# Gathers of 128 rows in place of 125 in a four-layer graph network on one core

## The chip, the cores and the metric

The kernel runs on one core of one Trainium2 chip. The metric is the device time in microseconds (us) from the start to the end of one execution. A core has TensorE (PE), VectorE (DVE), ScalarE (ACT), GpSimd (POOL) and SyncE (SP), and 16 DMA engines that move data between HBM and the on-chip memory.

## The reference

Four graph layers follow each other, each added to its input and normalised over the 128 features (`_layernorm`). `x` has 100000 rows of 128 numbers, and there are 25000 edges (`src`, `dst`), sorted by `dst`. Cut to what matters:

```python
h_neigh = segment_sum(x[src], dst) / maximum(cnt, 1)
x = ln(x + concat([x, h_neigh]) @ W + b)                  # layer 0
x = ln(x + (x + A x + A A x + A A A x) / 4)               # layer 1, A: weighted sum over edges
x = ln(x + gcn(gcn(gcn(x))) propagated once more)         # layer 2, self loops included
w = mlp(radial_embedding(edge_weight))
x = ln(x + segment_sum(message(x[src], w, edge_attr), dst) @ W_out)   # layer 3
```

Every layer reads rows of a table by an index that comes from `src`: `x[src]`. These reads are the gathers. What lies between them is transposes, products with 128x128 weights, sums over runs of equal `dst` (done as a scan), and normalisations.

## The kernel before

The edges are cut into tiles of P = 125 rows. J = 4 such tiles stand side by side in one buffer ([125, 4, 128] numbers), so a buffer holds C = 500 edges, and there are two of each, A and B. A pass over k handles a pair, A and B, and 25 pairs (`PAIRS`) make a round. There are nine rounds, 0 to 8, after a setup of some 290 us in which masks and index columns are made; a part of round 0's gathers is issued within it.

Line 556 stands in `gather(dst, src, index, sm)` and issues J = 4 indirect DMAs, one for each of the four columns of the buffer; one of them reads 125 rows of 512 bytes at the 125 row numbers that stand in one column of the index tile `iw`. In round 0 a pair has 16 such instructions: `g_src` (by `src`) and `g_dst` (by `dst`) for A and for B, both out of `x`. In rounds 1 to 7 it has 8, `g_src` for A and B out of `table[r - 1]`, the table that the round before wrote. In round 8 it has 8 gathers out of `table[7]`, and 8 indirect scatters (line 635, `out_dram`) of 125 rows each into the result.

POOL works through its own list. Before it fills a buffer again it waits until PE has transposed the last content (semaphore `e_T`, in round 8 `xg_T`, in round 0 also `x_T`), and once a pair it copies the next index columns into the other `iw` (lines 565 and 567). The index is `src_i` in round 0, `slot_or_zero` in rounds 1 to 3 (a row of the table, or its one zero row, for edges whose source receives nothing) and `slot_or_local` from round 4 on.

```python
def gather(dst, src, index, sm):
    for j in range(J):
        pool.indirect_dma_start(
            out=dst[:, j, :], out_offset=None, in_=src,
            in_offset=bass.IndirectOffsetOnAxis(ap=index[:, j:j + 1], axis=0)
        ).then_inc(sm, 16)
```

PE then waits for all four landings (`got_src`), transposes the four tiles with `to_cols` (line 674) into a PSUM bank, and DVE sums over runs in `scan` (line 1493). Beside the edges, the rounds 0 to 6 carry the node rows: loads of `x_in`, transposes, the products of layers 0 and 2, their normalisations (lines 685, 807, 818, 1442, 981) and stores to the result. SP issues all plain loads and stores, on a queue of its own. At the start of a round POOL waits until the stores of the round before have landed (`put_e`).

`g_dst` has a second use: from round 3 on SP loads a table's own rows into it (`self_in[0]`), 125 rows as before.

Of the kernel before, what the change touches and what calls it, by code (L numbers as in the profile page):

```python
# [23 lines left out]
I32 = mybir.dt.int32  # L24
# [4 lines left out]
N, E, D = 100000, 25000, 128  # L29
P = 125  # L30
J = 4
# [47 lines left out]
def gnn_kernel(nc, a, out):  # L79
    with ExitStack() as ctx:  # L80
        def sb(name, shape, dt=F32):
            return ctx.enter_context(nc.sbuf_tensor(name, shape, dt))
# [4 lines left out]
        def dram(name, shape):  # L87
            return nc.dram_tensor(name, shape, F32, kind="Internal").ap()

        def pair_of(name, shape, dt=F32):  # L90
            return [sb(f"{name}_{b}", shape, dt) for b in range(2)]

        def pair_sem(name):
            return [sem(f"{name}_{b}") for b in range(2)]
# [3 lines left out]
        table = [dram(f"table{r}", (E + 1 if r < 3 else 2 * E, D)) for r in range(8)]  # L98
# [44 lines left out]
        centre = sb("centre", [NB, 1])  # L143
        eps_col = sb("eps_col", [128, 3])

        iw = pair_of("iw", [P, 4 * J], I32)
        g_src = pair_of("g_src", [P, J, D])
        g_dst = pair_of("g_dst", [P, J, D])
        x_in = pair_of("x_in", [P, J, D])
        xT = pair_of("xT", [128, C])  # L150
        z_sb = pair_of("z_sb", [P, J, D])
# [76 lines left out]
        got_src = pair_sem("got_src")  # L228
        got_dst = pair_sem("got_dst")
# [26 lines left out]
        def wait(eng, name, index, sep=False):  # L256

            if isinstance(index, int) and index < 0:
                return
            (wait_own if sep else lambda e, x, v: e.wait_ge(x, v))(eng, s[name], index + 1)  # L260
# [278 lines left out]
        def _(pool):  # L539
# [5 lines left out]
                      allow_small_or_imprecise_dtypes=True).then_inc(s["setup_pool"], 1)  # L545
            pool.iota(centre[:, :], pattern=[[0, 1]], base=0, channel_multiplier=-1,
                      allow_small_or_imprecise_dtypes=True).then_inc(s["setup_pool"], 1)
            pool.wait_ge(s["setup_pool"], 4)
            pool.affine_select(out=ident[:, :], in_=ident[:, :], compare_op=ALU.not_equal, fill=1.0,
                               base=0, pattern=[[-1, 128]], channel_multiplier=1  # L550
                               ).then_inc(s["setup_pool"], 1)
# [2 lines left out]
# [7 lines that stand above are left out]
            def indices(r, k, q):  # L561

                index = src_i if r == 0 else slot_or_zero if r < 4 else slot_or_local
                pair = bass.ds(k * 2 * J, 2 * J)
                pool.tensor_copy(iw[q][:, 0:2 * J], index[:, pair]).then_inc(s["idx"], 1)
                if r == 0:
                    pool.tensor_copy(iw[q][:, 2 * J:4 * J], dst_i[:, pair]).then_inc(s["idx"], 1)

            def indices_there(r, k):
                wait_own(pool, s["idx"], 2 * (k + 1) if r == 0 else (r + 1) * PAIRS + k + 1)  # L570

            def body(r, k, q, more=True):


                G = 2 * (r * PAIRS + k)
                indices_there(r, k)
                for b in range(2):

                    def from_src():
                        gather(g_src[b], a["x"] if r == 0 else table[r - 1], iw[q][:, b * J:(b + 1) * J],  # L580
                               got_src[b])

                    if r == 0:
                        wait(pool, "x_T", G + b - 2, sep=True)
                        from_src()
                    wait(pool, "e_T", G + b - 2, sep=True)
                    if b and more:
                        indices(r, k + 1, 1 - q)
                    if r == 0:
                        gather(g_dst[b], a["x"], iw[q][:, (2 + b) * J:(3 + b) * J], got_dst[b])  # L590
                    else:
                        from_src()

            for r in range(ROUNDS - 1):
                if r:
                    wait(pool, "e_T", 2 * r * PAIRS - 1)
                    pool.wait_ge(s["cols"], 3)
                    pool.wait_ge(s["setup_out"], 7 * 16)
                indices(r, 0, 0)
                if r:  # L600
                    for b in range(2):
                        pool.wait_ge(put_e[b], LOAD * PAIRS * r)
                        if r >= 4:
                            pool.wait_ge(put_loc[b], 3 * LOAD * PAIRS)
                            pool.wait_ge(put_l3[b], LOAD * PAIRS)
                body(r, 0, 0)
                with pool.Fori(0, (PAIRS - 3) // 2) as step:
                    for i in (1, 2):
                        body(r, step * 2 + i, i % 2)
                body(r, PAIRS - 2, 1)  # L610
                body(r, PAIRS - 1, 0, more=False)
# [8 lines left out]
            def gather8(k, q, more=True):  # L620
                indices_there(8, k)
                for b in range(2):
                    wait(pool, "xg_T", 2 * k + b - 2, sep=True)
                    if b and more:
                        indices(8, k + 1, 1 - q)
                    gather(g_src[b], table[7], iw[q][:, b * J:(b + 1) * J], got_src[b])

            def scatter8(k, q):

# [10 lines left out]
            def targets(k, q):  # L640
                for b in range(2):
                    wait_dma(pool, put_fin[b], k - 1, 16 * J, sep=True)
                pool.tensor_copy(ow[q][:, :], out_row[:, bass.ds(k * 2 * J, 2 * J)]).then_inc(s["ow_rdy"], 1)

            gather8(0, 0)
            targets(0, 0)
            gather8(1, 1)
            gather8(2, 0)
            scatter8(0, 0)
            def step8(k, q, more=True):  # L650
# [17 lines left out]
        def _(pe):  # L668
# [22 lines left out]


            last_first = {3: 6 * PAIRS - 1, 6: 2 * (PAIRS + NODE_PAIRS) - 1}
            pe.wait_ge(s["setup_pool"], 5)
            pe.wait_ge(s["cols"], 1)


# [564 lines left out]
        def _(dve):  # L1262
# [16 lines left out]
            for q in range(3):  # L1279
                st.inc(v.memset(pick3[32 * q:32 * q + 1, :], 1.0))  # L1280
            dve.wait_ge(s["setup_in"], n_setup_in[0])
            dve.wait_ge(s["setup_pool"], 5)
            st.inc(v.tensor_copy(tf[:, :, :, :], dst_tile[:, :, :, :]))
            st.inc(v.tensor_copy(first[:, :], dst_tile[:, :, 1, 0]))

# [493 lines left out]
```

## Time and profile before

| | |
|---|---|
| median of 3 runs | 4336.78 us (4334.84 to 4337.64) |
| span of the profiled execution | 4327.8 us; its own time is not recorded beside it |
| mean granted clock of TensorE | 0.78 |
| instructions | 82092 |
| busy: PE, DVE, ACT, POOL | 71%, 74%, 54%, 66% of the span |
| round 0 after the setup | 290 to 912 us |
| rounds 1 to 7 | begin at 934, 1299, 1661, 2077, 2497, 2918 and 3323 us (first gather) |
| round 8 | from 3681 us to the end |

Times in the views count from the first instruction. "L556" is line 556 of the kernel. Busy time is that in which an engine executes; "issue" is time in which nothing that the profile shows held it up. The chain is followed back from the last instruction, at each step to what released it, and its shares by line are shares of the stretch asked for. Queue q0 (software_dynamic) carries the transfers that POOL issues, q1 (hardware_dynamic) those of SP.

### The profile page before, as it was taken

Reading aid. Unit: us, or ns where it says so; the run is one execution under the profiler, and the core shown is the slowest. Engines: PE = TensorE matmul, PEld = TensorE weight load, DVE = VectorE, ACT = ScalarE, POOL = GpSimd, SP = SyncE. Lnnn points to the kernel's source line nnn. Section 1 sums busy time; section 2 is a strip of 40 time slices with the busy share of each in tenths; the row PEclk is TensorE's granted clock in tenths of the full one; section 3 lists DMA queues with packets and bytes.
Section 4 is the critical chain, followed back from the end, with each engine's and each line's share of the span. In section 5 each row is a group of like instructions: output and inputs, shape, how many; then the busy total and the mean of one; then the engine's idle time right before and its main releaser. Section 6 shows DMA issues by size and latency. Waiting matters only on the chain.

```text
span 4327.8 us, 82092 instructions
## 1 busy us (share of the span) xinstructions
PE 3069.9 (71%) x16150; PEld 2308.7 (53%) x16150; DVE 3196.9 (74%) x10386; ACT 2334.5 (54%) x5908; POOL 2845.2 (66%) x2484
## 2 busy tenths in 40 slices
PE   6987777768888884222688878878997555555654
PEld 6975556556666663212566656654554454444443
DVE  7887776769998997888788978883333888555554
ACT  0006666657776774445789879885444555111111
POOL 2018888867767776666566566656665776777777
PEclk9759998989999996555899999995555555776676
DMA  4425656666655665666566556554454988322232
GB/s 93 92 63 150 164 159 159 164 160 154 147 140 138 147 150 140 165 164 165 133 161 159 149 143 163 154 149 108 120 122 114 207 210 197 93 77 77 79 80 63
DMA packets 899472, 592.09 MB, mean 137 GB/s; under 512 B 184806, under 2 KB 816283, under 8 KB 899404
## 3 DMA queue, kind: packets, MB, share of 16 engines
q1 hardware_dynamic: 723404, 449.52, 39.6%
q0 software_dynamic: 176000, 141.85, 15.3%
q14 instruction: 48, 0.39, 0.0%
q8 instruction: 20, 0.33, 0.0%
HBM read 339.72 MB, written 250.40 MB: 136 GB/s over the span
## 4 chain that ended last, share of the span: by engine, by line
DVE 24%; issue 19%; POOL 19%; PE 17%; ACT 12%; DMA 5%; SPq 2%; DVEq 1%; ACTq 1%; POOLq 0%
POOL g_src L556 11%; POOL g_dst L556 4%; DVE run L1493 4%; ACT x_out L981 3%; ACT e_out L981 3%; DVE z_st L1442 3%; POOL out_dram L635 3%; PE ps_e L685 3%; PE ps_h L859 2%; DMA work<-in_edge_weight_dram 2%; DVE u_st L1442 2%; SPq L287 2%; PE ps_e L708 2%; PE ps_h L708 2%; DVE v_sb L1537 2%
## 5 line engine op out<-in xcount | busy, mean ns | idle before, releaser
L556 POOL DMA_INDIRECT g_src<-table,iw x1600 | 2028.0, 1267 | 812.2 <-issue 576.6
L556 POOL DMA_INDIRECT g_src<-in_x_dram,iw x200 | 261.7, 1309 | 310.5 <-PE ps_xT L674 250.1
L1493 DVE TENSOR_TENSOR_SCAN run<-mask,run,ps_e 128x500 f32<-128x500 f32 (+1 forms) x275 | 344.0, 1251 | 145.1 <-PE ps_e L674 119.7
L674 PE MATMUL ps_e<-ident,g_src 125*128 125x125 f32 x1300 | 245.1, 322 | 234.9 <-DMA g_src<-table,iw 234.9
L981 ACT ACTIVATE x_out<-v_sb,u_nb,u_rs 125x128 f32<-125x128 f32 x1000 | 411.5, 494 | 0.0
L674 PEld LDWEIGHTS ps_e<-ident,g_src 125*128 125x128 f32 x1300 | 182.2, 168 | 356.3 <-issue 212.2
L679 PE MATMUL ps_r<-ident,run 128*125 128x128 f32 x600 | 127.0, 345 | 305.6 <-DVE run L1493 302.9
L807 PE MATMUL ps_h<-x2T,w_gcn 128*128 128x500 f32 x500 | 278.5, 641 | 57.2 <-ACT x2T L981 43.1
L685 PEld LDWEIGHTS ps_h<-w_gcn,h2T 128*125 128x125 f32 x2000 | 269.9, 202 | 75.3 <-issue 72.2
L635 POOL DMA_INDIRECT out_dram<-e_out,ow x200 | 242.8, 1214 | 85.2 <-issue 74.3
L679 PEld LDWEIGHTS ps_r<-ident,run 128*125 128x125 f32 x600 | 97.4, 231 | 368.4 <-DVE run L1493 256.7
L556 POOL DMA_INDIRECT g_dst<-in_x_dram,iw x200 | 251.0, 1255 | 58.0 <-issue 53.7
L685 PE MATMUL ps_h<-w_gcn,h2T 128*125 128x128 f32 x2000 | 282.6, 288 | 0.8 <-issue 0.8
L981 ACT ACTIVATE xdT<-ps_e 128x500 f32<-128x500 f32 x100 | 58.4, 584 | 404.2 <-PE ps_e L674 403.9
L1442 DVE BATCH_NORM_STATS2 z_st<-z_sb 125x6 f32<-125x128 f32 x1000 | 217.3, 280 | 75.8 <-ACT z_sb L981 75.8
L685 PE MATMUL ps_z<-w_sage_self,xT 128*125 128x128 f32 x2000 | 261.5, 274 | 12.1 <-ACT xT L981 12.1
L818 PE MATMUL ps_h<-h1T,w_gcn 128*128 128x500 f32 x500 | 254.5, 590 | 11.1 <-ACT h1T L981 10.3
L685 PEld LDWEIGHTS ps_z<-w_sage_self,xT 128*125 128x125 f32 x2000 | 241.9, 189 | 23.5 <-ACT xT L981 12.5
L981 ACT ACTIVATE e<-ps_e,col_dv 125x128 f32<-125x128 f32 x500 | 142.0, 371 | 178.9 <-PE ps_e L685 178.8
L674 PE MATMUL ps_xT<-ident,g_src 125*128 125x125 f32 x500 | 111.0, 364 | 164.4 <-DMA g_src<-table,iw 141.0
L1442 DVE BATCH_NORM_STATS2 u_st<-v_sb 125x6 f32<-125x128 f32 x1000 | 218.1, 281 | 8.5
L1561 DVE TENSOR_TENSOR e<-e,b_row 125x512 f32<-125x512 f32 x150 | 100.5, 670 | 165.2 <-ACT e L981 165.2
(249 smaller groups left out, 8160.6 us busy)
## 6 DMA issues: line engine op xcount, KB each, us to landing
table<-e_out SPq DMA_DIRECT2D x400, 224.0 KB
g_dst<-table SPq DMA_DIRECT2D x300, 224.0 KB
x_in<-in_x_dram SPq DMA_DIRECT2D x200, 224.0 KB
out_dram<-x_out SPq DMA_DIRECT2D x200, 224.0 KB
table<-loc SPq DMA_DIRECT2D x150, 224.0 KB
loc<-table SPq DMA_DIRECT2D x150, 224.0 KB
g_src<-table,iw POOLq DMA_INDIRECT x1600
work<-in_dst_ext_dram SPq DMA_DIRECT2D x50, 250.5 KB
```

The costliest lines, as they stand in the source:

```text
L556: pool.indirect_dma_start(out=dst[:, j, :], out_offset=None, in_=src, in_offset=bass.IndirectOffsetOnAxis(ap=index[:, j:j + 1], axis=0)).t ...
L635: pool.indirect_dma_start(out=out, out_offset=bass.IndirectOffsetOnAxis(ap=ow[q][:, i:i + 1], axis=0), in_=e_out[b][:, j, :], in_offset=No ...
L674: i = nc.tensor.transpose(ps[bank][:, j * P:(j + 1) * P], src(j), ident[0:P, 0:P])
L679: i = nc.tensor.transpose(rows(bank)[:, j, :], src[:, j * P:(j + 1) * P], ident[:, :])
L685: i = mm(rows(bank)[:, j, :], lhs[:, j * P:(j + 1) * P], w, start=(j == 0 if bias is not None else True), stop=bias is None, skip_group_ch ...
L708: mm(fr[:, j, :], step_u[h][b][:, j * P:(j + 1) * P], diff[:, h, :], start=(h == 0), stop=(h == 1))
L807: mm(ps["h1"][:, 0:C], w_gcn[0][:, :], x2T[b][:, :], start=True, stop=True).then_inc(s["h1_ps"], 1)
L818: mm(ps["h2"][:, 0:C], w_gcn[1][:, :], h1T[b][:, :], start=True, stop=True).then_inc(s["h2_ps"], 1)
L981: return nc.scalar.activation(out_, in_, func, bias=bias, scale=scale)
L1442: q.inc(v.bn_stats(sts[:, j, :], x[:, j, :]))
L1493: v.tensor_tensor_scan(run[b][:, :], mask[:, bass.ds(g * C, C)], xT[b][:, :] if r == 0 else ps[e_bank(r, b)][:, 0:C], run[1 - b][:, C - 1: ...
L1561: v.tensor_tensor(e2[b][:, :, :], e1[b][:, :, :], b4(b_row[r - 3][0:P, :]), ALU.add).then_inc(s["e_biased"], 1)
```

## The change

The index tiles and the two gather buffers get 128 partitions in place of 125. The old names are views of the first 125 partitions, so that all who read them, and the index copies that write them, stay as they were. POOL sets both index tiles to zero in the setup. The three rows of `iw` from 125 to 127 are never written again, so each gather reads its table's row 0 three times more, into partitions that nobody reads. All 2000 gathers change, the 200 scatters do not.

```diff
-        iw = pair_of("iw", [P, 4 * J], I32)
-        g_src = pair_of("g_src", [P, J, D])
-        g_dst = pair_of("g_dst", [P, J, D])
+        iw_all = pair_of("iw", [128, 4 * J], I32)
+        iw = [t[0:P] for t in iw_all]
+        g_src_all = pair_of("g_src", [128, J, D])
+        g_dst_all = pair_of("g_dst", [128, J, D])
+        g_src = [t[0:P] for t in g_src_all]
+        g_dst = [t[0:P] for t in g_dst_all]
...
-            pool.wait_ge(s["setup_pool"], 4)
+            for t in iw_all:
+                pool.memset(t[:, :], 0).then_inc(s["setup_pool"], 1)
+            pool.wait_ge(s["setup_pool"], 6)
...
-                        gather(g_src[b], a["x"] if r == 0 else table[r - 1], iw[q][:, b * J:(b + 1) * J],
+                        gather(g_src_all[b], a["x"] if r == 0 else table[r - 1], iw_all[q][:, b * J:(b + 1) * J],
...
-                        gather(g_dst[b], a["x"], iw[q][:, (2 + b) * J:(3 + b) * J], got_dst[b])
+                        gather(g_dst_all[b], a["x"], iw_all[q][:, (2 + b) * J:(3 + b) * J], got_dst[b])
...
-                    gather(g_src[b], table[7], iw[q][:, b * J:(b + 1) * J], got_src[b])
+                    gather(g_src_all[b], table[7], iw_all[q][:, b * J:(b + 1) * J], got_src[b])
...
-            pe.wait_ge(s["setup_pool"], 5)
+            pe.wait_ge(s["setup_pool"], 7)
...
-            dve.wait_ge(s["setup_pool"], 5)
+            dve.wait_ge(s["setup_pool"], 7)
```

## Rows read from the trace of the kernel before

**Rows 1.** The page: span, DMA queues (packets, MB, share of 16 engines), chain by engine.
```profile
span 4327.8 us, 82092 instructions
...
q1 hardware_dynamic: 723404, 449.52, 39.6%
q0 software_dynamic: 176000, 141.85, 15.3%
...
DVE 24%; issue 19%; POOL 19%; PE 17%; ACT 12%; DMA 5%; SPq 2%; DVEq 1%; ACTq 1%; POOLq 0%
```
**Rows 2.** Chain that ended last, 290 to 912 us (round 0), by line.
```profile
by line: POOL g_src L556 35.5%; POOL g_dst L556 29.8%; issue 26.0%; POOL iw L565 0.8%; DMA g_dst<-in_x_dram,iw 0.7%; POOL iw L567 0.6%; PE ps_r L685 0.5%; PE ps_z L685 0.5%; PE ps_e L685 0.4%; PE ps_e L674 0.3%; PE ps_h L685 0.3%; PE ps_xT 
```
**Rows 3.** Chain that ended last, 3681 to 4328 us (round 8), by line.
```profile
by line: POOL g_src L556 33.1%; issue 31.8%; POOL out_dram L635 17.3%; DMA out_dram<-e_out,ow 4.5%; DMA g_src<-table,iw 2.0%; PE ps_h L685 1.0%; DVE e_out L1452 0.8%; PE ps_e L674 0.7%; DVE e_st L1442 0.7%; POOL ow L643 0.7%; DVE e L1712 0.
```
**Rows 4.** Chain that ended last, 2918 to 3300 us (round 6), by line.
```profile
by line: PE ps_h L859 22.7%; PE ps_xT L685 12.3%; PE ps_e L685 12.3%; PE ps_h L848 11.2%; PE ps_x2T L848 11.1%; PE ps_xT L674 6.2%; PE ps_e L674 6.2%; PE ps_z L674 5.1%; PE ps_r L674 5.0%; DVE run L1493 1.0%; issue 0.9%; DMA g_src<-table,iw
```
**Rows 5.** Chain that ended last, 3323 to 3656 us (round 7), by line.
```profile
by line: issue 21.4%; ACT loc L981 7.4%; DVE run L1493 7.3%; ACT e L981 7.1%; POOL g_src L556 6.5%; DMA loc<-table 6.2%; DVE e_out L1452 5.7%; ACT e_out L981 4.5%; DVE e_st L1442 3.5%; DVE e L1597 3.4%; DVE e L1600 3.4%; DVE e L1602 3.4%; S
```
**Rows 6.** POOL alone by stretch: length us, busy us (instructions), clock, DMA share, GB/s.
```profile
216.00:912.00 696.00, 498.51 (x430) 0.87 0.55 144
...
1299.00:1661.00 362.00, 256.15 (x225) 0.98 0.58 142
...
3323.00:3681.00 358.00, 255.31 (x225) 0.50 0.85 198
```
**Rows 7.** Stretches: length, busy us of PE, PEld, DVE, ACT, POOL, clock, DMA.
```profile
290.00:910.00 620.00, 454.96 (x2818) 359.00 (x2818) 440.43 (x1680) 381.11 (x936) 496.82 (x429) 0.90 0.58 152
934.00:1278.00 344.00, 289.28 (x1836) 219.96 (x1837) 309.96 (x1135) 252.03 (x573) 254.76 (x223) 0.98 0.62 151
```
**Rows 8.** Groups of POOL instructions: count, busy us, mean ns, idle before.
```profile
L556 POOL DMA_INDIRECT g_src<-table,iw x1600 | 2028.0, 1267 | 812.2 <-issue 576.6 <-PE ps_e L674 177.4 <-DMA table<-e_out 39.6
L556 POOL DMA_INDIRECT g_src<-in_x_dram,iw x200 | 261.7, 1309 | 310.5 <-PE ps_xT L674 250.1 <-issue 59.8 <-POOL iw L567 0.3
L556 POOL DMA_INDIRECT g_dst<-in_x_dram,iw x200 | 251.0, 1255 | 58.0 <-issue 53.7 <-POOL iw L567 3.7 <-PE ps_xT L674 0.3
L635 POOL DMA_INDIRECT out_dram<-e_out,ow x200 | 242.8, 1214 | 85.2 <-issue 74.3 <-DMA out_dram<-e_out,ow 4.9 <-DVE e_out L1452 3.2
```
**Rows 9.** Tile g_src: durations in ns, least, median, most.
```profile
L556 POOL DMA_INDIRECT g_src<-table,iw x1600: 1205/1209/1961, 934.1 to 4281.0; - x178
```
**Rows 10.** Timeline of POOL, round 0: start us, us, instruction, idle before.
```profile
607.53 1.21 POOL L556 DMA_INDIRECT g_src<-in_x_dram,iw  x1 [0.30 <-issue]
609.05 2.06 POOL L556 DMA_INDIRECT g_src<-in_x_dram,iw  x1 [0.30 <-issue]
```
**Rows 11.** Chain pieces in which a gather lands: start us, us.
```profile
898.95 4.08 DMA g_dst<-in_x_dram,iw
...
1685.16 5.26 DMA g_src<-table,iw
...
4280.98 3.32 DMA g_src<-table,iw
```
**Rows 12.** DMA queues, 4323 to 4328 us (the last scatter alone).
```profile
DMA  0034340100000000000000000000000000000000
...
DMA packets 80, 0.06 MB, mean 12 GB/s; under 512 B 60, under 2 KB 65, under 8 KB 80
...
q0 software_dynamic: 80, 0.06, 4.9%
```
**Rows 13.** DMA queues, 24 to 44 us (12 gathers).
```profile
q0 software_dynamic: 960, 0.78, 16.6%
```
**Rows 14.** DMA queues, 1299 to 1641 us (round 2).
```profile
q0 software_dynamic: 15835, 12.90, 20.8%
```
**Rows 15.** DMA queues, 2077 to 2473 us (round 4).
```profile
q0 software_dynamic: 15785, 12.87, 13.7%
```
**Rows 16.** Timeline of POOL in the setup.
```profile
19.40 0.44 POOL L565 COPY iw<-src_i 125x8 int32<-125x8 int32 x1 [17.37 <-DMA mb<-in_mlp_b_dram]
```

## The prediction

> **What bounds the kernel now.** I read the page first: 4327.8 us of span, and a chain that is shared between DVE, POOL, PE, ACT and "issue", so no one engine bounds the whole [rows 1]. The chain by line, taken round by round, then splits the program in two. In round 0 it runs through POOL: the two gather lines hold 65% of it and the gaps between them most of the 26% of "issue" [rows 2]. In round 8 it does so again, with the gathers at 33.1%, the scatters at 17.3% and 31.8% of gaps [rows 3]. In the rounds between it does not. Round 6 is PE alone, matmul after matmul [rows 4]; in round 7 the gathers hold 6.5%, behind ACT and DVE [rows 5]. POOL is busy in 256 of 362 us in round 2 and in 255 of 358 us in round 7 [rows 6].
>
> The grain of a gather is one instruction of POOL: 1.21 us, then 0.30 us of gap, so 1.51 us from one to the next [rows 10]; the median of 1600 is 1209 ns [rows 9]. Eight of them make a pair of tiles in rounds 1 to 8, sixteen in round 0. The number that sits on the path: round 0 after the setup has 24 pairs of 16, which is 384 (430 instructions of POOL from 216 to 912 us, of which 46 are index copies [rows 6]), and round 8 has 200, together 584.
>
> **What a gather of 125 rows is on the DMA engines.** This decides what the change touches. All 2200 indirect transfers share queue q0, with 176000 packets [rows 1], so 80 each; 12 gathers alone leave 960, again 80 each [rows 13]. The last transfer by itself has 80 packets: 60 under 512 B, 5 under 2 KB and 15 above that [rows 12]. 15 packets of 8 rows and 5 of one row are 125 rows. That fits 5 engines with 25 rows each (3 packets of 8 and one of 1), the other 11 with only tiny packets: 11 x 5 + 5 completions = 60. The busy shares agree: in 40 slices of 0.125 us none is above 0.4, and 5 of 16 is 0.31 [rows 12]. A transfer on all 16 engines at once would show higher digits.
>
> The Trainium skill (DMA: Bandwidth & Descriptors, "Why a DMA increments its semaphore by 16 and not by 1") states the rule behind this: the engine count is the largest number up to 16 that divides the slowest dimension, hence 5 for 125 and 16 for 128, while every engine posts its completion. The trace agrees, with its 15, 5 and 60. By the page alone the transfer would be spread three times as wide, which says nothing of what POOL pays.
>
> **The change, part by part.**
> - Transfer. With 128 rows over 16 engines each moves 8 rows in one packet, where 5 engines had three and a row one after the other. The time of a large packet: q0's engine time per transfer is 4.9% x 16 x 5 us = 3.9 us when alone [rows 12], 13.7% x 16 x 396 us over 15785/80 = 197 gathers, 4.4 us, in round 4 [rows 15], and 20.8% x 16 x 342 us over 198, 5.7 us, in round 2 [rows 14]. Divided by 15 (tiny packets counted as nothing) that is 0.26, 0.29 and 0.38 us. A landing loses two such packets: 0.5 to 0.8 us, and I take 0.65.
> - Where a landing counts. POOL does not wait for it in rounds 0 and 8, where it always has the other buffer to fill. On the chain a landing gather appears 14 times, 3.2 to 5.3 us each: once near the start of each of rounds 1 to 7, once more in 3 and 7, at the end of round 0 and four times in round 8 [rows 11]. 14 x 0.65 = 9.1 us gained. If the landing hides elsewhere it is nothing; at 0.8 us each it is 11 us.
> - Issue by POOL. No gather or scatter of another row count is in the trace, so this price has to be bounded. From below the change: if all of the 1209 ns goes by rows, three more cost 3 x 9.7 = 29 ns, times 584 = +17 us. The other way: each engine now gets 26 entries (25 and a completion, tiny or not), afterwards 9. If the 1209 ns goes by those, an instruction loses 17/26, 0.79 us. Round 8 then saves 200 x 0.79 = 158 us. Round 0 saves less than its 384 x 0.79 = 303, for PE, busy 455 of 620 us, comes next; the best packed engine of round 1 reaches 310 of 344, 90%, so round 0 stops near 505 us, a gain of 115 [rows 7]. Together 273 us. I take zero: a gather's median of 1209 ns [rows 9] and a scatter's mean of 1214 ns [rows 8], in the other direction and with its own index tile, are nearly one number, which looks like a cost of the instruction, not of its content.
> - Stretched gathers. Some take far longer, such as 2.06 us [rows 10]. In round 0 the excess over 1.209 us is 261.7 + 251.0 - 400 x 1.209 = 29 us [rows 8, 9]. If it comes from POOL writing entries that DVE's accesses block, fewer entries shorten it, by 29 us at most; I count nothing.
> - Rows added. 2000 x 3 x 512 B = 3.1 MB on 592 MB moved by the two queues [rows 1], 0.5%, hidden under the packets that go. All three come from row 0, last in the last engine's packet. A shared row may cost something: the rounds whose index falls back on one zero row have the 5.7 us per gather, against 4.4 in round 4 [rows 14, 15]. That is 1.3/16, 0.1 us for an engine with its eight rows, so under 0.1 us here.
> - Edges of POOL's list. Two memsets of 128x16 and a later semaphore count lie in the 17.37 us in which POOL waits for the setup loads before its first index copy [rows 16]: nothing. PE and DVE wait for 7 in place of 5, and both wait for those loads or later work anyway. Without that cover it would be under 1 us. PE, DVE and ACT read the same 125 partitions.
>
> **Sum.** 4327.8 - 9.1 + 0 = 4318.7 us of span. The runs' median, 4336.8, is 9.0 us above this execution's span; I keep that distance: 4327.7, given as 4328 us.
>
> **Rivals.**
> - The issue gets shorter. For it: the entries per engine fall from 26 to 9, and the stretch shows that POOL's time is not fixed. Against it: the 1205 to 1209 ns floor [rows 9], the same for all indices. Price: with the stretch alone -29 - 9, about 4299 us; with 0.17 us per gather 584 x 0.17 = 99, about 4229; at the bound 273, near 4055.
> - The issue gets longer, and the result is slower. Place: POOL's instruction at line 556 in rounds 0 and 8. At 29 ns, +17 - 9 = +8 us, 4345 us. It outweighs the earlier landings from 9.1/584 = 16 ns on and passes 0.2% (8.7 us) from 30 ns; without the landing gain it is 4354 us. Rounds 1 to 7 take it without loss: eight times 29 ns is 0.23 us a pair, and POOL's slack in the 342 us of round 2 [rows 14] is (342 - 200 x 1.51)/25 = 1.6 us a pair, index copies included. For it: real rows on all 16 engines. Against it: POOL may handle the rows in groups, and 125 is then no cheaper than 128.
> - Nothing changes. The spread stays 5 wide, or row 0 eats what the spread gives; 4337 us. The rule would have to fail for gathers; the 80 packets speak against that. The Trainium skill (DMA: Bandwidth & Descriptors, "Anatomy of one DMA") counts many descriptors as cheap before their cost shows; by that rule the issue stays as it is, which no row here tests.
>
> **How the numbers follow.** Issue unchanged with earlier landings: 0.45, about half of it beyond 0.2% (0.2% is about what a measurement of this kernel can tell from no change), with a range of its own of 4321 to 4337. Shorter issue: 0.28, all faster. Longer issue: 0.20, of which 0.13 slower by over 0.2%. Nothing: 0.07, of which 0.02 slower. Faster 0.51, same 0.34, slower 0.15. The range: upwards to the row price without the landing gain, 4354; downwards to 0.17 us per gather, 4229, set at 4225, leaving about 0.1 below and 0.07 above.
>
> **What the profile after would show.** Right: q0 at about 16 + 16 = 32 packets per gather, so 64000 + 16000 for the scatters = 80000 in all, none of a single row from a gather; gathers still at a median of 1209 ns; the landing pieces of the chain near 2.7 to 3.2 us; round 0 still about 622 us and round 8 about 645, each within 3 us. Wrong: a median under 1190 or over 1225 ns, which multiplies by 584, or q0 still at 176000 packets. A shift of the loads in rounds 3 and 7, where transfers of q1 are on the chain [rows 5], would also break the sum.

## The result and the profile after

The changed kernel takes 4210.67 us (median of 4 runs, 4204.47 to 4213.35) against 4337.21 us before (4334.84 to 4339.85). The ratio is 0.9706, with a 95% interval of 0.9692 to 0.9719: 2.9% faster, 127 us. The forecast was 4328 us with a range of 4225 to 4354.

The page after, its span and its DMA queues (packets, MB, share of 16 engines), against [rows 1]:

```profile
span 4202.7 us, 82094 instructions
...
q1 hardware_dynamic: 723404, 449.52, 38.6%
q0 software_dynamic: 80000, 142.72, 18.6%
```

q0 has 80000 packets where it had 176000, as forecast: 32 per gather and 80 per scatter. That is one packet of 8 rows and a completion for each of the 16 engines.

The groups of POOL's instructions after (count, busy us, mean ns, idle before), against [rows 8], and under them the durations of the table gathers (ns, least, median, most), against [rows 9]:

```profile
L561 POOL DMA_INDIRECT g_src<-table,iw x1600 | 1618.0, 1011 | 1053.0 <-issue 479.5 <-PE ps_e L679 440.3 <-DMA table<-e_out 111.7
L640 POOL DMA_INDIRECT out_dram<-e_out,ow x200 | 241.9, 1209 | 96.5 <-issue 86.5 <-DMA out_dram<-e_out,ow 6.7 <-POOL ow L648 1.9
L561 POOL DMA_INDIRECT g_src<-in_x_dram,iw x200 | 211.3, 1057 | 315.0 <-PE ps_xT L679 255.3 <-issue 58.8 <-PE ps_e L679 0.6
L561 POOL DMA_INDIRECT g_dst<-in_x_dram,iw x200 | 207.6, 1038 | 57.7 <-issue 53.5 <-POOL iw L572 3.2 <-PE ps_xT L679 0.9
```

```profile
L561 POOL DMA_INDIRECT g_src<-table,iw x1600: 938/945/1751, 847.4 to 4156.1; - x178
```

This is where the time is. A gather's median fell from 1209 to 945 ns, its floor from 1205 to 938; the scatters, untouched, have a mean of 1209 ns where they had 1214. The gap between two instructions is 0.30 us as before.

The rounds in us, from the first gather of one to the first of the next, taken from POOL's timeline:

| round | before | after | difference |
|---|---|---|---|
| setup and 0 | 934.1 | 847.4 | -86.7 |
| 1 | 365.0 | 365.2 | +0.2 |
| 2 | 362.4 | 361.5 | -0.9 |
| 3 | 415.7 | 427.4 | +11.7 |
| 4 | 420.3 | 419.5 | -0.8 |
| 5 | 420.3 | 419.2 | -1.1 |
| 6 | 405.5 | 403.6 | -1.9 |
| 7 | 358.1 | 350.7 | -7.4 |
| 8 | 646.5 | 608.2 | -38.3 |

Setup with round 0, and round 8, whose chains ran through POOL [rows 2, 3], gained 125.0 us of the 125.1 between these two spans; the other rounds add up to nothing. All engines in round 0 after its setup part (length, busy us of PE, PEld, DVE, ACT, POOL, clock, DMA share), against [rows 7]:

```profile
290.00:826.00 536.00, 422.42 (x2834) 334.83 (x2835) 436.19 (x1690) 377.44 (x940) 413.88 (x430) 0.97 0.64 177
```

430 instructions of POOL in 536 us, in place of 429 in 620. The granted clock of TensorE rose from 0.90 to 0.97 in this stretch, in both cases a mean between its two levels, 1.2 and 2.4 GHz, and nearer the upper one. PE was busy in 79% of the stretch after, in 73% before.

A piece of the chain in which a gather lands in round 8 (start us, us), against the 3.32 us of [rows 11]:

```profile
4156.14 2.46 DMA g_src<-table,iw
```

The piece starts with the instruction, so 0.26 of its 0.86 us is the shorter issue and 0.60 the landing itself.

Queue q0 in round 2, 1212 to 1552 us, and then in round 4, 2001 to 2395 us, against [rows 14] and [rows 15]:

```profile
q0 software_dynamic: 6321, 12.97, 35.7%
```

```profile
q0 software_dynamic: 6300, 12.92, 13.2%
```

6321 packets are 198 gathers. 35.7% x 16 x 340 us / 198 = 9.8 us of engine time for a gather in round 2, where it was 5.7; in round 4, 13.2% x 16 x 394 / 197 = 4.2 us, where it was 4.4. So a gather got dearer for the DMA engines in round 2 and slightly cheaper in round 4. Round 3, the one that lost time, is like round 2 in this: 11.3 us, where it was 5.9.

### The profile page after: what moved, and what is told of

Its sections match the earlier page's. It is cut to its first block and busy times, and to the rows that moved or that the text cites. A ratio compares the mean times of both kernels' runs of the same rounds, so it can differ in the third digit from the quotient of the medians.

```text
span 4202.7 us, 82094 instructions
## 1 busy us (share of the span) xinstructions
PE 3025.0 (72%) x16150; PEld 2283.9 (54%) x16150; DVE 3180.7 (76%) x10386; ACT 2329.7 (55%) x5908; POOL 2345.9 (56%) x2486
## 5 line engine op out<-in xcount | busy, mean ns | idle before, releaser
L561 POOL DMA_INDIRECT g_src<-table,iw x1600 | 1618.0, 1011 | 1053.0 <-issue 479.5
L561 POOL DMA_INDIRECT g_src<-in_x_dram,iw x200 | 211.3, 1057 | 315.0 <-PE ps_xT L679 255.3
L812 PE MATMUL ps_h<-x2T,w_gcn 128*128 128x500 f32 x500 | 265.3, 613 | 57.1 <-ACT x2T L986 42.6
L640 POOL DMA_INDIRECT out_dram<-e_out,ow x200 | 241.9, 1209 | 96.5 <-issue 86.5
L690 PEld LDWEIGHTS ps_h<-w_gcn,h2T 128*125 128x125 f32 x2000 | 255.0, 192 | 66.1 <-issue 63.2
L690 PE MATMUL ps_h<-w_gcn,h2T 128*125 128x128 f32 x2000 | 269.1, 279 | 0.8 <-issue 0.8
L690 PE MATMUL ps_z<-w_sage_self,xT 128*125 128x128 f32 x2000 | 261.0, 273 | 11.4 <-ACT xT L986 11.4
L561 POOL DMA_INDIRECT g_dst<-in_x_dram,iw x200 | 207.6, 1038 | 57.7 <-issue 53.5
L690 PEld LDWEIGHTS ps_e<-w_gcn,xdT 128*125 128x125 f32 x1000 | 138.2, 213 | 158.5 <-DVE xdT L1505 158.5
```

The lines of the kernel that those rows point to most:

```text
L561: pool.indirect_dma_start(out=dst[:, j, :], out_offset=None, in_=src, in_offset=bass.IndirectOffsetOnAxis(ap=index[:, j:j + 1], axis=0)).t ...
L640: pool.indirect_dma_start(out=out, out_offset=bass.IndirectOffsetOnAxis(ap=ow[q][:, i:i + 1], axis=0), in_=e_out[b][:, j, :], in_offset=No ...
L690: i = mm(rows(bank)[:, j, :], lhs[:, j * P:(j + 1) * P], w, start=(j == 0 if bias is not None else True), stop=bias is None, skip_group_ch ...
L812: mm(ps["h1"][:, 0:C], w_gcn[0][:, :], x2T[b][:, :], start=True, stop=True).then_inc(s["h1_ps"], 1)
```

## The experiments

**What the issue goes by.** Four kernels change one number, the rows of each gather:

```diff
-                        out=dst[:, j, :], out_offset=None, in_=src,
-                        in_offset=bass.IndirectOffsetOnAxis(ap=index[:, j:j + 1], axis=0)
+                        out=dst[0:126, j, :], out_offset=None, in_=src,
+                        in_offset=bass.IndirectOffsetOnAxis(ap=index[0:126, j:j + 1], axis=0)
```

and the same with 127, 120 and 124; the last two set both gather buffers to zero first and leave out the last rows of each tile.

> Gathers of 126 rows, no other edit to the changed kernel (one spare row). Theory (entries): POOL's time goes by the entries that each engine's ring gets, a + 15.5 ns x entries, with 26 entries and 1209 ns at 125 rows, 9 entries and 945 ns at 128. 126 rows divide by 14, so 14 engines with 9 rows and a completion: 10 entries, a median of 960 ns, q0 with 48 packets per gather (112000 in all), about 4220 us. Rival (whole groups): a gather is fast only when its rows fill whole groups of 16; then 126 rows stay at 1209 ns and the time near 4337 us.

> Gathers of 127 rows. Entries: 127 is prime, so one engine gets all of it, 128 entries, 805 + 128 x 15.5 = 2790 ns per gather and about 3.1 us from one to the next; 2000 of them alone are 6.2 ms, so about 6.6 ms in all, q0 with some 560000 packets. Rival (whole groups): 1209 ns and 4337 us, as 125. Rival (rows): 1200 ns.

> Gathers of 120 rows: the last five rows of each tile are left out and stay zero, so that part of the computation is missing. Entries: 15 engines with 8 rows and a completion are 9 entries, the same 945 ns as 128 rows, about 4210 us. Rival (whole groups): 1209 ns, since 120 is no multiple of 16. Rival (rows): below 945 ns.

> Gathers of 124 rows: the last row of each tile is left out and stays zero. Entries: 4 engines with 31 rows are 32 entries, 1302 ns, slower than the 1209 ns of 125 rows although a row less is read; 93 ns x 584 = 54 us more than the kernel before, about 4390 us. Both rivals: 1209 ns or less, 4337 us or less.

The gathers' durations in ns and q0's packets, in the order 126, 127, 120, 124:

```profile
L561 POOL DMA_INDIRECT g_src<-table,iw x1600: 992/997/2042, 855.5 to 4162.4; - x178
```
```profile
q0 software_dynamic: 112000, 140.81, 17.4%
```

```profile
L561 POOL DMA_INDIRECT g_src<-table,iw x1600: 2544/2548/3274, 1460.0 to 6564.1; - x178
```
```profile
q0 software_dynamic: 560000, 156.93, 15.0%
```

```profile
L563 POOL DMA_INDIRECT g_src<-table,iw x1600: 978/983/2072, 852.4 to 4159.6; - x178
```
```profile
q0 software_dynamic: 80000, 134.59, 16.2%
```

```profile
L563 POOL DMA_INDIRECT g_src<-table,iw x1600: 1286/1290/1983, 969.7 to 4348.6; - x178
```
```profile
q0 software_dynamic: 176000, 141.60, 15.2%
```

| rows | engines | entries per engine | median ns | packets of q0 | time, us |
|---|---|---|---|---|---|
| 128 | 16 | 9 | 945 | 80000 | 4210.67 |
| 120 | 15 | 9 | 983 | 80000 | 4208.03 (one run) |
| 126 | 14 | 10 | 997 | 112000 | 4210.67 (one run) |
| 125 | 5 | 26 | 1209 | 176000 | 4337.21 |
| 124 | 4 | 32 | 1290 | 176000 | 4397.68 (one run) |
| 127 | 1 | 128 | 2548 | 560000 | 6616.85 (one run) |

All four packet counts are those of the theory: the number of engines is the largest up to 16 that divides the rows, and every engine's ring gets as many entries as the busiest one, tiny ones where it has no rows. The number of engines follows the rule of the Trainium skill (DMA: Bandwidth & Descriptors, "Why a DMA increments its semaphore by 16 and not by 1"), and the traces agree with it. That the rings are filled to one length is read from the packet counts: 127 rows on one engine make 16 packets and a completion there, and 16 engines with 17 packets each make the 272 per gather that were counted. The durations lie on one line, 865 ns + 13.2 ns x entries, which gives 984, 997, 1208, 1287 and 2555; only the gather on 16 engines is 39 ns below it, for a reason that no run here shows. Both rivals fall: 124 rows take longer than 125, and 126, no multiple of 16, are nearly as fast as 128. The 15.5 ns of the expectation was read from two points that mixed the slope with the 39 ns. 126 rows give the whole gain, with a gather 52 ns longer, because that trace lacks two losses of the changed kernel that the next sections look at: its round 3 takes 417.6 us in place of 427.4, and a gap in round 8 is absent.

**Where it acts.** The changed kernel with 128 rows in rounds 0 and 8 alone:

```diff
-            def gather(dst, src, index, sm):
+            def gather(dst, src, index, sm, n=128):
...
-                               got_src[b])
+                               got_src[b], 128 if r == 0 else P)
```

> 128 rows in rounds 0 and 8 alone, 125 in rounds 1 to 7. Theory: the gain is POOL's shorter issue where POOL is on the path, 87 us in round 0 and 38 us in round 8; rounds 1 to 7 together gave nothing (round 3 lost 12 us, round 7 gained 7). So round 3 is back at 416 us, round 7 at 358, and the time is about 4206 us, level with the whole change at 4211. Rival: the middle rounds have a share of the gain, and the time is over 4225 us.

4201.85 us (4201.57 to 4205.11), ratio to before 0.9692 (0.9676 to 0.9708). Nothing is lost, as expected: rounds 1 to 7 give no net gain. By the medians it is even 9 us faster than the whole change; the two profiled executions differ by 2.4 us only, since that of the changed kernel was the fastest of its four. Round 3 took 422.1 us (416 expected), round 7 357.8, and round 8 597.5 in place of 608.2, with the same code in it. Round 3 thus differs between executions with 125 rows: 415.7 us before, 422.1 here, 420.8 in `zeros125` below. The loss of 11.7 us in the table above is 5 to 12 us, by which of them one takes. The last 11 us, in round 8, are a gap of POOL. Two first scatters of a pair in the changed kernel's round 8 (start us, us, idle before):

```profile
3706.06 1.33 POOL L640 DMA_INDIRECT out_dram<-e_out,ow  x1 [1.21 <-issue]
...
3730.79 1.23 POOL L640 DMA_INDIRECT out_dram<-e_out,ow  x1 [2.53 <-issue]
```

In every third pair the gap is 1.1 to 1.3 us longer, and the profile names nothing that POOL waited for. From the fifth pair on, the last two left out, the pairs take 23.1 to 23.7 us with `edges08`; in the changed kernel two take as long and the third 24.4 to 24.6. The gap is there in `zeros128` and `spares_apart` below too, and absent from `rows126`, so it belongs to neither the zero row nor row 0. What causes it stays open.

**The shared row.** Two kernels ask what made the gathers of rounds 1 to 3 dearer for the DMA engines. One gives each partition its own zero row, in place of one for all edges whose source receives nothing; the other moves the spare rows away from row 0.

```diff
-        table = [dram(f"table{r}", (E + 1 if r < 3 else 2 * E, D)) for r in range(8)]
+        table = [dram(f"table{r}", (E + P if r < 3 else 2 * E, D)) for r in range(8)]
...
-                sp.dma_start(table[r][E:E + 1, :], zero_row[:, :]).then_inc(s["setup_out"], 16)
+                sp.dma_start(table[r][E:E + P, :], zero_row[:, :]).then_inc(s["setup_out"], 16)
...
-            st.inc(v.tensor_scalar(col["c7"][:, :], col["c7"][:, :], float(E), None, ALU.add))
+            st.inc(v.tensor_tensor(col["c7"][:, :], col["c7"][:, :], col["zrow"][:, :], ALU.add))
```

(`zrow` is E plus the partition's number, subtracted before and added here.) And the spares:

```diff
-                pool.memset(t[:, :], 0).then_inc(s["setup_pool"], 1)
+                pool.iota(t[:, :], pattern=[[7, 4 * J]], base=0, channel_multiplier=131
+                          ).then_inc(s["setup_pool"], 1)
```

> The whole change, and in place of one zero row 125 zero rows, one for each partition, so that the rows missing in rounds 1 to 3 are read from 125 places. Theory (one hot row): q0's engine time per gather in rounds 1 to 3 falls from 9.1, 9.8 and 11.3 us to about 4.2 as in round 4, and round 3 from 427 us to 416 or below: about 4199 us. Rival (16 engines at once, whatever they read): the 9 to 11 us and 427 us stay, 4211 us.

> The whole change with the spare rows at 48 different places of the table (16375 and up) in place of row 0. One hot row (the zero row): the spares are beside the point, q0's engine time per gather in rounds 1 to 3 stays at 8 or more, within 5 us of 4211. Rival (row 0 of the spares is what is hot): it falls to 6 or less, round 3 back to 416, 4199 us.

> The kernel before, gathers of 125 rows on 5 engines, with 125 zero rows alone. If reading the one zero row was already slow, q0's engine time per gather in rounds 1 to 3 falls from 5.8 to about 4.4 us and round 3 from 416 to about 403 us: 4337 - 15 = 4322 us. Rival (the hot row hurts only when 16 engines read it at once): no change, 4337 us.

4175.18 us (4175.06 to 4177.41) for `zeros128`, ratio 0.9628 (0.9612 to 0.9644), against 0.9706 of the change; 4210.8 us (4208.48 to 4212.1) for `spares_apart`, ratio 0.9709; 4340.51 us (4337.49 to 4348.26, 10 runs) for `zeros125`, ratio 1.0013 (1.0003 to 1.0022). q0 in round 2 of `zeros128` (340 us), of `spares_apart` (340 us) and of `zeros125` (342 us):

```profile
q0 software_dynamic: 6336, 12.99, 14.1%
```

```profile
q0 software_dynamic: 6323, 12.97, 35.7%
```

```profile
q0 software_dynamic: 15840, 12.90, 16.4%
```

That is 3.9, 9.8 and 4.5 us of engine time per gather. The zero row is what is slow, and the three spare reads of row 0 are beside the point. Before the change it already cost 5.7 - 4.5 = 1.2 us of engine time per gather at 5 engines; at 16 it costs 5.9. The other row counts lie between. Round 2 of `rows124`, `rows126` and `rows120` (340 us each), with one zero row for 4, 14 and 15 engines:

```profile
q0 software_dynamic: 15738, 12.78, 21.0%
```

```profile
q0 software_dynamic: 9455, 12.74, 31.7%
```

```profile
q0 software_dynamic: 6322, 12.16, 28.4%
```

These are 5.8, 8.8 and 7.8 us per gather: much dearer on 14 engines and more, though not in strict order. `edges08`, on 5 engines, has 6.4 where the kernel before has 5.7, so an execution can differ by that much.

That `zeros128` is 24 us faster than expected comes from round 3, which was expected at 416 us or below and took 400.9. But `zeros125` shows that at 5 engines this cost no time: here my expectation of 15 us was wrong and its rival right. With 125 rows the waits of round 3 are no shorter for it. The chain of that round in the kernel before, 1661 to 2077 us, runs through SP's load of the edge lengths:

```profile
by line: DMA work<-in_edge_weight_dram 19.7%; issue 15.7%; SPq L287 11.8%; DVE e_st L1442 8.4%; DVE e L1584 8.1%; DVE e L1587 8.1%; DVE loc L1581 7.8%; DVE e_mv L1445 4.3%; POOL g_src L556 3.2%; DMA g_src<-table,iw 2.2%; DVE run L1493 1.6%;
```

PE's wait for the gather and DVE's for that load in the same round (us in total, times, longest):

```profile
PE ps_xT L674 <- DMA g_src<-table,iw: 62.4, 25, 7.1
...
DVE work L1613 <- DMA work<-in_edge_weight_dram: 27.3, 20, 2.8
```

With `zeros125` they are 60.4 and 34.9 us in total. DVE's wait after, and then PE's and DVE's with `zeros128`:

```profile
DVE work L1618 <- DMA work<-in_edge_weight_dram: 42.8, 24, 2.9
```

```profile
PE ps_xT L681 <- DMA g_src<-table,iw: 22.4, 11, 6.4
...
DVE work L1620 <- DMA work<-in_edge_weight_dram: 15.3, 18, 1.7
```

In the changed kernel DVE waits 42.8 us in place of 27.3 for that small load. With the zero rows apart it waits 15.3, 27.5 less, and round 3 takes 400.9 us in place of 427.4, 26.5 less: at 16 engines the slow reads are what held the load up. The other traces go the same way: 42.2 and 43.1 us of this wait in rounds of 427.4 and 428.2 us (`scatter128`, `spares_apart`), and 11.4 in 399.7 (`all128_zeros`). How one delays the other (both use the same 16 DMA engines) is argued, not shown. Against the kernel before round 3 is 14.8 us shorter, so in this round shorter issue and earlier landing were worth 15 us (up to 21 against the other executions with 125 rows), hidden by a loss of 26.5. The setup also writes 125 rows in place of one.

**The scatters.**

```diff
+            for t in ow_all:
+                pool.memset(t[:, :], N).then_inc(s["setup_pool"], 1)
...
-                            out=out, out_offset=bass.IndirectOffsetOnAxis(ap=ow[q][:, i:i + 1], axis=0),
-                            in_=e_out[b][:, j, :], in_offset=None, bounds_check=N - 1,
+                            out=out, out_offset=bass.IndirectOffsetOnAxis(ap=ow_all[q][:, i:i + 1], axis=0),
+                            in_=e_out_all[b][:, j, :], in_offset=None, bounds_check=N - 1,
```

> The whole change, and the 200 scatters of round 8 with 128 rows too, the three spare ones with a row number past the end, which the bounds check drops. Entries per engine fall from 26 to 9 there as well: the scatter's median from 1.20 us to about 0.94, 200 x 0.26 = 53 us at most, of which round 8 keeps 38 to 53: 4158 to 4173 us. Rival (the gathers' price is one of reading an index, the scatter's is not): scatter stays at 1.20 us and 4211 us.

4154.19 us (4150.93 to 4155.89), ratio 0.9578 (0.9562 to 0.9594), 56 us below the change and 4 below the range expected. The scatters' durations:

```profile
L644 POOL DMA_INDIRECT out_dram<-e_out,ow x200: 977/982/1306, 3635.1 to 4147.8; - x100
```

From 1192 ns (in the kernels that leave them at 125) to 982: 210 ns, less than the 264 of the gathers; no run shows why. 200 x 0.21 = 42 us; round 8 went from 608.2 to 557.2 us, 51, so some 9 us more left it, about what the irregular gap had cost: in this trace only two of the pairs are longer than the rest, 23.3 us in place of 21.2 to 21.8.

**All together.**

> Gathers and scatters of 128 rows and 125 zero rows together. If the three act in different places (rounds 0 and 8, round 8, round 3) their gains add: 4211 - 56.5 - 35.5 = about 4119 us. Rival (they meet a common bound in round 8 or at the turns of the rounds): 4140 us or more.

4127.07 us (4121.73 to 4130.6), ratio 0.9514 (0.9498 to 0.9530): 4.9% below the kernel before and 84 us below the change. The sum expected was 4119 us, so 84 of 92 us were had: most of the gains add, because they act in round 8 (557.7 us) and round 3 (399.7 us) apart.

## Why the prediction was wrong

- **What bounds the kernel: right.** Rounds 0 and 8 through POOL, the others not. With 584 gathers on the path, 584 x 0.264 = 154 us; 87 + 38 = 125 were seen there. In round 0, of 384 x 0.264 = 101 us, 12 went into stretched gathers: their excess over the median grew from 29 to 211.3 + 207.6 - 400 x 0.945 = 41 us. In round 8, of 53 us, some 11 went into the gap described above.
- **What a gather is on the DMA engines: right**, down to the packets, and now shown with five row counts.
- **Issue by POOL, the step that failed.** I took zero because gather and scatter have nearly the same duration. Both had 125 rows and so 26 entries, so their likeness could not tell a fixed cost from one per entry. The bound of the other side (17 of 26 parts, 0.79 us) named the right quantity and was three times too large: 17 x 13.2 + 39 = 264 ns, with 865 ns that no entry moves. The slower rival, 9.7 ns a row, had no part in it. With the case's own number put in, its formula gives 4337 - 154 - 9 = 4174 us, 37 below the measured time. The stretched gathers (12), the gap (11) and round 3 (5 to 12) make up most of that. The last rival, that many entries cost nothing to speak of, fell too: each costs 13.2 ns of POOL.
- **The range** stopped at 0.17 us per gather, and the result is 14 us beyond it. I had given the shorter issue 0.28 although the trace counted the entries for me; the sum went by a likeness that fits either option.
- **Transfer and landing: the size right** in the pieces of round 8 (0.60 us, 0.65 forecast), the effect not apart from the rest: the landings at a round's start are worth a few us in rounds 4 to 6 (0.8, 1.1 and 1.9 with all else). In round 7, 7.4 us.
- **Stretched gathers:** fewer entries do not shorten them, for the excess rose. The offered explanation, that POOL's writes of entries are what is blocked, is not supported in that form.
- **Rows added, mis-sized.** I estimated under 0.1 us for the spare rows on a shared row. The spares are free (`spares_apart`), but with the zero row that the index already had, a gather went from 5.7 to 9.8 us of engine time in round 2, now that 16 engines read it in place of 5. The forecast took the shared row's price as fixed by what the trace showed at a width of 5, and so missed the 5 to 12 us lost in round 3.
- **Setup: right**, nothing seen there.

## What to carry to other kernels

Before costing an indirect DMA, divide its rows: the engine count and the entries per engine follow from it, and GpSimd pays for the entries, so 125 rows cost 26, 126 cost 10 and 128 cost 9. When two operations have the same duration, ask whether they differ in the quantity that is in question before taking it as fixed. And when a transfer gets wider, look for the address that all its parts share.

## What the runs showed that was not expected

- POOL's time for an indirect DMA is 865 ns and 13.2 ns for each entry of an engine's ring, over 9 to 128 entries at five row counts, and 39 ns less at the sixth, with 16 engines. A gather of 127 rows takes 2548 ns.
- One 512-byte row read by many gathers is slow, and far more so on many engines: 5.7 us of engine time per gather at 5 engines and 9.8 at 16, against 4.5 and 3.9 with the zero rows apart.
- TensorE's granted clock in round 0 was 0.97 after, 0.90 before, with the same matmuls packed into 536 us in place of 620.
